# Graph block with two GCN layers: aggregation by the integer count matrix, the degree factors moved behind the rectifier, and a shorter norm and store tail

### What is the reference?

```python
def _layernorm(x, eps=1e-05): ...                    # over the features

h = maximum(_layernorm(x), 0)
# L0: h @ W + b, three diffusion steps with adj / row_sum, weighted sum, relu
x = x + L0(h)
h = maximum(_layernorm(x), 0)
# L1, with deg = number of edges into a node, norm = dinv[src] * dinv[dst]
def _gcn_conv(x, W, b):
    return segment_sum(x[src] * norm[:, None], dst) @ W + b
z  = relu(_gcn_conv(h, W1, b1))                      # D -> H
z  = _gcn_conv(z, W2, b2)                            # H -> D
zk = z.reshape(N, 8, 64)
zk = zk / maximum(sqrt(sum(zk * zk, axis=2)), 1e-12)
out = x + zk.reshape(N, D)
```

### Which lines change?

The first aggregation uses the integer counts `m_t`, which need one part, in place of `dinv[src] * m_t` in a high and a low part: 16 matmuls in place of 24, and the three VectorE operations, the ScalarE operation and the TensorE products that made the two parts are gone. The factor that is left out is positive, so it passes the rectifier: the hidden tiles carry `sqrt(deg)` times what they carried, their bias is seeded in the bank as `sqrt(deg) * b1` ahead of the matmuls (the first two tiles by ScalarE, the others by VectorE), and the result of W2 is scaled by `1 / deg` in place of `dinv`. ScalarE then reads a hidden tile once (rectified to `z_hi`) in place of twice. The seed of the output bank, `sqrt(deg) * b2`, is written by ScalarE late in the hidden loop in place of eight matmuls with one row. At the end, the norms start from ScalarE's reciprocal square root in place of square root and VectorE reciprocal; scaling and adding run as one VectorE operation for each group of 64 columns in the second half, and as ScalarE, GpSimd and VectorE operations in the first; two stores go out from ScalarE's queue and two from SyncE's.

```diff
-    WARM_NORM = 8, 6
+    WARM_NORM = 16, 8
...
-        ps_z = [ps[0], ps[1], ps[6]]
+        ps_z = [ps[4], ps[5], ps[6]]
-        ps_out = [ps[4], ps[5]]
+        ps_out = [ps[0], ps[1]]
...
# SyncE
-                    sp.dma_start(bias2[:], b2.rearrange("(o k) -> o k", o=1)).then_inc(bias2_in, 16)
-            for t in range(NT):
-                for k, at in enumerate(halves):
-                    sp.wait_ge(half_done[k], t + 1)
-                    sp.dma_start(out_rows[t][:, at], work[:, t, at]).then_inc(stored, 16)
+                    sp.dma_start(bias2[:], b2.partition_broadcast(P)).then_inc(bias2_in, 16)
+            for k, t, parts in ((1, 0, NG // 2), (0, 0, ADDS)):
+                sp.wait_ge(part_done[k][t], parts)
+                sp.dma_start(out_rows[t][:, halves[k]], work[:, t, halves[k]]).then_inc(stored, 16)
...
# ScalarE
-            nc.scalar.activation(ready[:], ones_r[:, 0:1].bitcast(F32), ACT.Sqrt).then_inc(table_ready, 1)
+            nc.scalar.activation(ready[:], ones_r[:, 0:1].bitcast(F32), ACT.Abs_reciprocal_sqrt).then_inc(table_ready, 1)
...
-            act.wait_ge(dinv_done, 1)
-            for t in range(NT):
-                nc.scalar.activation(dinv_eye[:, t, :], ident, ACT.Copy,
-                                     scale=dinv[:, t:t + 1]).then_inc(dinv_eye_done, 1)
+            act.wait_ge(deg_root_done, 1)
+            for t in range(NT):
+                nc.scalar.activation(root_eye[:, t, :], ident, ACT.Copy,
+                                     scale=deg_root[:, t:t + 1]).then_inc(root_eye_done, 1)
...
-            act.wait_ge(m_scaled_done, NT)
-            nc.scalar.activation(m_hi[:], ps_m, ACT.Copy).then_inc(m_hi_done, 1)
+            act.wait_ge(root_ps_done, 1)
+            nc.scalar.activation(root_bc[:], ps_root, ACT.Copy).then_inc(root_bc_done, 1)
             split_hi(3, 0)
-            act.wait_ge(deg_root_ps_done, 1)
-            nc.scalar.activation(root_row[:], ps_deg_root, ACT.Copy).then_inc(root_row_done, 1)
             act.wait_ge(bias1_ps_done, 1)
             nc.scalar.activation(bias1[:], ps_bias1, ACT.Copy).then_inc(bias1_done, 1)
+            act.wait_ge(q_lo_done, NT)
+            act.wait_ge(root_bc_done, 1)
+            act.wait_ge(bias1_done, 1)
+            for j in range(2):
+                nc.scalar.activation(ps_z[j][:, 0:N], root_bc[:], ACT.Copy,
+                                     scale=bias1[:, j:j + 1]).then_inc(z_first_seeded, 1)
             split_hi(3, 1)
...
-                nc.scalar.activation(ps_z[j % ZR][:, 0:N], ps_z[j % ZR][:, 0:N], ACT.Relu,
-                                     bias=bias1[:, j:j + 1]).then_inc(z_relu_done, 1)
                 if j >= ZR:
                     act.wait_ge(z_used, j - ZR + 1)
-                act.wait_ge(z_relu_done, j + 1)
-                nc.scalar.activation(z_hi[:, j % ZR, :], ps_z[j % ZR][:, 0:N], ACT.Copy).then_inc(z_hi_done, 1)
+                nc.scalar.activation(z_hi[:, j % ZR, :], ps_z[j % ZR][:, 0:N], ACT.Relu).then_inc(z_hi_done, 1)
...
+                if j in (11, 12):
+                    k = j - 11
+                    for t in range(NT):
+                        nc.scalar.activation(ps_out[k][:, t * HALF:(t + 1) * HALF], bias2[:, halves[k]], ACT.Copy,
+                                             scale=deg_root[:, t:t + 1]).then_inc(out_seeded, 1)
...
-                nc.scalar.activation(root[:, k], total[:, k], ACT.Sqrt, bias=tiny[:]).then_inc(root_done, 1)
+                nc.scalar.activation(inv[:, k], total[:, k], ACT.Abs_reciprocal_sqrt, bias=tiny[:]).then_inc(inv_done, 1)
+            act.wait_ge(factor_done[0], 1)
+            for t in range(NT):
+                for g in range(NG // 2):
+                    cols = slice(g * GROUP, (g + 1) * GROUP)
+                    nc.scalar.activation(temp[:, t, cols], ps_out[0][:, t * HALF + g * GROUP:t * HALF + (g + 1) * GROUP],
+                                         ACT.Copy, scale=factor[:, 0, t, g:g + 1]).then_inc(scaled_done, 1)
+            for k in (1, 0):
+                act.wait_ge(part_done[k][1], NG // 2 if k else ADDS)
+                act.dma_start(out_rows[1][:, halves[k]], work[:, 1, halves[k]]).then_inc(stored, 16)
...
# VectorE
-            for t in range(NT):
-                dve.wait_ge(dinv_ps_done, 1)
-                nc.vector.tensor_tensor(ps_m[:, t, :], ps_dinv, m_t[:, t, :].bitcast(F32),
-                                        ALU.mult).then_inc(m_scaled_done, 1)
-            dve.wait_ge(m_hi_done, 1)
-            dve.wait_ge(m_scaled_done, NT)
-            nc.vector.tensor_tensor(m_lo[:], ps_m, m_hi[:].bitcast(F32), ALU.subtract).then_inc(m_lo_done, 1)
+            dve.wait_ge(deg_done, NT)
+            nc.vector.reciprocal(inv_deg[:], deg[:]).then_inc(inv_deg_done, 1)
...
+            def z_seed(j):
+                nc.vector.tensor_scalar(ps_z[j % ZR][:, 0:N], root_bc[:], bias1[:, j:j + 1], None,
+                                        ALU.mult).then_inc(z_seeded, 1)
...
-                nc.vector.tensor_tensor(z_lo[:, j % ZR, :], ps_z[j % ZR][:, 0:N], z_hi[:, j % ZR, :].bitcast(F32),
-                                        ALU.subtract).then_inc(z_lo_done, 1)
+                nc.vector.scalar_tensor_tensor(out=z_lo[:, j % ZR, :], in0=ps_z[j % ZR][:, 0:N], scalar=0.0,
+                                               in1=z_hi[:, j % ZR, :].bitcast(F32), op0=ALU.max,
+                                               op1=ALU.subtract).then_inc(z_lo_done, 1)
+                if j + ZR < HT:
+                    dve.wait_ge(z_lo_done, j + 1)
+                    z_seed(j + ZR)
...
-            def inverse(k):
-                dve.wait_ge(root_done, k + 1)
-                return mine(nc.vector.reciprocal(inv[:, k], root[:, k]))
...
-            def scaled(k, t, n_before):
-                dve.wait_ge(dve_own, n_before)
-                nc.vector.tensor_tensor(
-                    temp[:, t, halves[k]].rearrange("p (g k) -> p g k", k=GROUP),
-                    factor[:, k, t].unsqueeze(2).broadcast_to([P, NG // 2, GROUP]),
-                    ps_out[k][:, t * HALF:(t + 1) * HALF].rearrange("p (g k) -> p g k", k=GROUP),
-                    ALU.mult).then_inc(scaled_done, 1)
...
+            def finished(k, t):
+                dve.wait_ge(factor_done[k], 1)
+                for g in range(NG // 2):
+                    cols = slice(k * HALF + g * GROUP, k * HALF + (g + 1) * GROUP)
+                    nc.vector.scalar_tensor_tensor(out=work[:, t, cols],
+                                                   in0=ps_out[k][:, t * HALF + g * GROUP:t * HALF + (g + 1) * GROUP],
+                                                   scalar=factor[:, k, t, g:g + 1], in1=x_sb[:, t, cols],
+                                                   op0=ALU.mult, op1=ALU.add).then_inc(part_done[k][t], 1)
+            limited(1, n1)
+            for t in range(NT):
+                finished(1, t)
+            dve.wait_ge(scaled_done, NG)
+            nc.vector.tensor_tensor(work[:, 1, halves[0]], temp[:, 1, halves[0]], x_sb[:, 1, halves[0]],
+                                    ALU.add).then_inc(part_done[0][1], ADDS)
...
# TensorE
-            pe.wait_ge(root_row_done, 1)
-            pe.wait_ge(bias2_in, 16)
-            for k, cols in enumerate(halves):
-                for t in range(NT):
-                    product(ps_out[k][:, t * HALF:(t + 1) * HALF],
-                            [(root_row[:, t * P:(t + 1) * P], bias2[:, cols])], start=t == 0, stop=False,
-                            skip_group_check=True)
+            pe.wait_ge(var2_done, 1)
             keep_warm(ps_b[1], WARM_NORM[1])
-            pe.wait_ge(m_lo_done, 1)
             for s in range(NT):
                 pe.wait_ge(h1_hi_done, s + 1)
-                for part in (m_hi, m_lo):
-                    for c in range(DT):
-                        product(ps_agg[c][:, 0:N], [(node_hi[:, s, c * P:(c + 1) * P], part[:, s, :])],
-                                start=s == 0 and part is m_hi, stop=False)
+                for c in range(DT):
+                    product(ps_agg[c][:, 0:N], [(node_hi[:, s, c * P:(c + 1) * P], m_t[:, s, :])],
+                            start=s == 0, stop=False)
                 for c in range(DT):
                     pe.wait_ge(h1_lo_done, 2 * s + c * P // HALF + 1)
-                    product(ps_agg[c][:, 0:N], [(node_lo[:, s, c * P:(c + 1) * P], m_hi[:, s, :])],
+                    product(ps_agg[c][:, 0:N], [(node_lo[:, s, c * P:(c + 1) * P], m_t[:, s, :])],
                             agg_ps_done if s == NT - 1 else None, start=False, stop=s == NT - 1)
...
+                pe.wait_ge(z_seeded, j - 1)
```

More of the change, by code:

```diff
@@ L125, in gnn_block @@
         h0t = temp[:].rearrange("p t d -> p (t d)").rearrange("p (c n) -> p c n", n=N)
-        root_row = sb("root_row", [1, N])
-        bias2 = sb("bias2", [1, D])
-        m_hi, m_lo = poly_hi, poly_lo
+        root_bc = sb("root_bc", [P, N])
+        bias2 = sb("bias2", [P, D])
```

(118 more changed lines are left out.)

3 lines of the change are left out of this document (removed).

### What does the profiler show before the change?

One profiled execution on the slowest core, in us unless ns is written; L12 is line 12 of the kernel. 1 busy time (PEld: TensorE's weight loads), 2 busy tenths in 40 slices (PEclk: granted clock), 3 DMA queues, 4 the chain that ended last, 5 costly groups with the idle time before them and its releaser, 6 DMA issues.

```text
span 98.5 us, 1561 instructions
## 1 busy us (share of the span) xinstructions
PE 84.1 (85%) x555; PEld 71.0 (72%) x555; DVE 42.9 (44%) x103; ACT 48.9 (50%) x106; POOL 49.1 (50%) x53
## 2 busy tenths in 40 slices
PE   5995579988989979999999999999999999998000
PEld 4673365742658656989999999999999999997000
DVE  5899990029871399850320111111011111126980
ACT  3207086016769842779986667773322233345300
POOL 5008800000999502999999999999940000000050
PEclk9999999999999996699999999999999999999985
DMA  2699600008947950019391920000000000000014
GB/s 37 139 366 411 233 0 7 0 7 276 385 187 243 408 205 0 0 40 366 57 366 58 330 77 0 0 0 0 0 0 7 0 0 0 0 0 0 0 53 160
DMA packets 6232, 10.88 MB, mean 110 GB/s; under 512 B 705, under 2 KB 1233, under 8 KB 6226
## 3 DMA queue, kind: packets, MB, share of 16 engines
q1 hardware_dynamic: 5938, 10.78, 31.6%
q10 hardware_dynamic: 288, 0.02, 0.2%
HBM read 10.27 MB, written 0.52 MB: 110 GB/s over the span
## 4 chain that ended last, share of the span: by engine, by line
PE 69%; DVE 15%; ACT 4%; POOL 4%; issue 2%; DMA 2%; DVEq 0%; ACTq 0%; POOLq 0%
PE bank L717 59%; PE bank L754 4%; DVE raw L515 4%; PE bank L798 2%; POOL shift L307 2%; POOL rstd L305 2%; DMA edge_i<-in_src 2%; PE bank L923 2%; DVE temp L695 1%; ACT work L370 1%; DVE s_adj L539 1%; DVE bank L588 1%; DVE stats L600 1%; ACT node_hi L441 1%; DVE poly_lo L592 1%
## 5 line engine op out<-in xcount | busy, mean ns | idle before, releaser
L313 POOL TENSOR_TENSOR wt_lo<-raw,wt_hi 128x512 fp32r<-128x512 f32 x32 | 40.2, 1316 | 12.5 <-DVE poly_lo L556 12.5
L643 DVE TENSOR_TENSOR z_lo<-bank,z_hi 128x256 fp32r<-128x256 f32 x16 | 6.8, 424 | 34.9 <-ACT z_hi L462 34.9
L357 ACT ACTIVATE wt_hi<-raw 128x512 fp32r<-128x512 f32 x32 | 18.2, 627 | 0.0
L717 PE MATMUL bank<-feat_hi,wt_hi 128*128 128x256 f32 x64 | 16.1, 284 | 0.2 <-ACT feat_hi L447 0.2
L717 PE MATMUL bank<-feat_hi,wt_lo 128*128 128x256 f32 x64 | 16.0, 283 | 0.0
L456 ACT ACTIVATE bank<-bank,bias 128x256 f32<-128x256 f32 x16 | 7.2, 447 | 17.1 <-PE bank L717 17.1
L717 PE MATMUL bank<-wt_hi,z_lo 128*128 128x256 f32 (+1 forms) x48 | 15.4, 320 | 0.0
L717 PE MATMUL bank<-wt_hi,z_hi 128*128 128x256 f32 (+1 forms) x48 | 15.3, 319 | 0.0
L717 PE MATMUL bank<-wt_lo,z_hi 128*128 128x256 f32 (+1 forms) x48 | 15.2, 318 | 0.0
L717 PEld LDWEIGHTS bank<-feat_hi,wt_hi 128*128 128x128 f32 x64 | 12.2, 191 | 0.4 <-issue 0.4
L717 PEld LDWEIGHTS bank<-feat_hi,wt_lo 128*128 128x128 f32 x64 | 12.3, 192 | 0.0
(11 more groups left out here) (123 smaller groups left out, 107.4 us busy)
## 6 DMA issues: line engine op xcount, KB each, us to landing
raw<-in_L_gnn_W SPq DMA_DIRECT2D x9, 1024.0 KB, 6.2
x_sb<-in_x SPq DMA_DIRECT2D x2, 256.0 KB, 3.9
out<-work SPq DMA_DIRECT2D x4, 128.0 KB, 1.8
z_sb<-in_L_gnn_b SPq DMA_DIRECT2D x1, 256.0 KB, 5.3
edge_i<-in_dst ACTq DMA_DIRECT2D x1, 17.0 KB, 1.7
edge_i<-in_src SPq DMA_DIRECT2D x1, 17.0 KB, 2.0
dw_sb<-_L_gnn_diffusion_weights ACTq DMA_DIRECT2D x1, 2.0 KB, 3.7
bias_rows<-in_L_gnn_b SPq DMA_DIRECT2D x1, 8.0 KB, 7.1
```

The source lines that it names most:

```text
L313: nc.gpsimd.tensor_tensor(wt_lo[:, slot[u], c, :], raw[:, u % RAW, c, :], wt_hi[:, slot[u], c, :].bitcast(F32), ALU.subtract).then_inc(lo_ ...
L357: nc.scalar.activation(wt_hi[:, slot[u], c, :], raw[:, u % RAW, c, :], ACT.Copy).then_inc(hi_done[u], 1)
L643: nc.vector.tensor_tensor(z_lo[:, j % ZR, :], ps_z[j % ZR][:, 0:N], z_hi[:, j % ZR, :].bitcast(F32), ALU.subtract).then_inc(z_lo_done, 1)
L717: last = nc.tensor.matmul(bank, stationary, moving, start=start and i == 0, stop=stop and i == len(terms) - 1, skip_group_check=skip_group ...
```

### How fast was the old version?

| what | value |
|---|---|
| time, median of 3 runs | 101.36 us (100.47 to 104.87) |
| the profiled execution's own time | 100.7 us |
| its span in the profile | 98.5 us |
| TensorE busy | 84.1 us (85%) |
| VectorE, ScalarE, GpSimd busy | 42.9, 48.9, 49.1 us |
| mean granted TensorE clock | 0.968 |

### What was expected?

The prediction took TensorE's 336 matmuls, 45.77 us from 42.98 us on, as the bound. A net 2.0 us ahead of them and 0.8 us at the end made 2.8 us off 100.7 us: 97.9 us, range 96.6 to 99.4 us.

### What happened to the run time?

Run time went down by 3.3%.

The changed kernel takes 97.67 us (median of 4 runs, 96.97 to 98.29) against 101.0 us of the kernel before (4 runs, 100.47 to 104.87). The ratio is 0.9666, with a 95% interval of 0.9609 to 0.9723: faster by 3.3%. A run of the kernel before at 104.87 us was disturbed and is left out of the ratio.

What follows compares the result with a forecast made beforehand.

Steps and rivals of the forecast that it cites:

- The main cause: Ahead of the second layer norm: VectorE no longer builds the scaled count matrix first, so the norm starts about 2.0 us earlier.
- The hidden stage as a constant: From 42.98 us on: TensorE's 336 matmuls stay at 45.77 us, with seeds and the single rectified read running beside them.
- The earlier start of the norm: Second layer norm, at 35.04 us before: starts about 2.0 us earlier without VectorE's work on the scaled count matrix.
- ScalarE's seeds would hold up only the first tile: ScalarE's root_bc and two seeds may give back 0.6 us for the first tile; VectorE's chain to the second doesn't wait.
- Fewer matmuls: First aggregation: 16 matmuls in place of 24 save about 0.4 us more, as VectorE's low parts then set its end.
- The clock, the term that was mis-sized: If TensorE's low-clock stretch comes as late as before, it reaches into the hidden loop and costs 0.3 to 0.8 us.
- net of 2.0 us for the middle: Norm and aggregation ahead of the hidden stage: 2.2 to 2.4 us gained, 0.3 to 0.8 us possibly lost to the clock.
- The end: Behind the hidden stage: shorter norm chain, scaling plus adding of the second half done once; last store issued 0.8 us earlier.
- a shorter norm chain: At the end: the norm chain loses a reciprocal and a wait, part of the 0.8 us expected there.
- a last store that no longer stands last of four in one queue: At the end: the last add began near 95.2 us, its store last of four in one queue; part of 0.8 us.
- the prediction's other saving: At the end: scaling plus adding of the second half is done once, part of the 0.8 us expected there.

### Why was the prediction nearly the measured time, and where a term was wrong?

The forecast was 97.9 us: 2.0 us off in the middle of the kernel and 0.8 us off at its end. The median came out at 97.67 us, with all four runs inside the forecast's range. The main cause was named rightly, but the closeness of the number is in part luck: no run took 97.67 us. Two took about 97.0 us and two 98.3 us, and the median falls between them.

**The main cause.** The kernel is faster because VectorE no longer makes the scaled count matrix (two multiplications, a subtraction, with a ScalarE copy between) ahead of the second layer norm. To price them, filler matmuls were added in TensorE's waits, so that its clock stays at 2.4 GHz. With the four operations put back, their result unused, this kernel took 99.03 us (99.02 to 99.08), and without them 97.12 us (97.01 to 97.24). A third kernel without them, which differs in its stores alone and was timed beside the first, took 97.22 us. So the four operations cost 1.8 to 1.9 us, more than half of the measured 3.3 us.

**The hidden stage as a constant.** The prediction said that the 336 matmuls behind the aggregation bound the kernel at 45.77 us and keep their length, with bias seeds beside them. This held: in every profile in which the clock was full at the stage's start, they took 45.77 to 45.79 us. In the profiled execution of the changed kernel, where it was low, they took 46.09 us. VectorE's 14 seeds (6.8 us busy) cost nothing, since it has room there.

**The earlier start of the norm.** Forecast about 2.0 us; the trace shows 35.04 to 33.04 us. The forecast that ScalarE's seeds would hold up only the first tile also held: ScalarE's first high part started at 35.92 us, some 0.3 us behind its data (the prediction allowed 0.6), and the aggregation's low parts waited for VectorE instead (TensorE idle for 1.08 us until 38.47).

**Fewer matmuls.** Forecast: 0.4 us more from 16 matmuls in place of 24, as VectorE's low parts would then set the aggregation's end. With the high pass doubled (24 again) the kernel took 97.62 us (97.59 to 97.65), against 97.12 us for 16 at the same full clock: 0.5 us. The size was right at 2.4 GHz, the reason only in part. VectorE's low parts paced the first tile's low pass, but TensorE set the end: in the changed kernel the last low part was ready at 37.94 + 1.85 = 39.79 us, and TensorE began the last pass at 40.32 us. What is saved is the second tile's four matmuls, 0.12 us each. (The 4.01 us that the prediction reads as 24 matmuls are 21 of them, up to the first bank that ScalarE could read.) In the profiled execution of the changed kernel this gain can't be seen: the stage from norm to hidden matmuls took 8.26 us there, and 7.94 us in the kernel before.

**The clock, the term that was mis-sized.** The prediction let a late low stretch cost 0.3 to 0.8 us, because it might reach into the hidden stage. The cost is larger, since it falls on the aggregation as well. The changed kernel's own runs are at 98.29 us with mean clocks of 0.967 and 0.970 and at 96.97 and 97.05 us with 0.979 and 0.989, 1.3 us apart. The rows of the profiled one (98.29 us) show, against the kernel with the gaps filled, 8.26 - 7.49 = 0.77 us between the norm's start and the hidden stage's and 0.32 us inside the hidden stage, 1.1 us together; the other 0.2 us is the norm's start, 33.04 against 32.85 us.

The kernel before pays almost nothing for such a stretch. Its clock was low from about 37.5 to 40.9 us, and until 40.38 us VectorE's norm chain set the pace. Behind that the first tile's low pass took 41.18 - 40.38 = 0.80 us. In the kernel with the gaps filled, at full clock, it took 39.01 - 38.28 = 0.73 us, as it waits for VectorE's low parts there too. First the rows of the kernel before (granted clock behind POOL's count, then the timeline), then those with the gaps filled:

```profile
37.00:38.00 1.00, 1.00 (x7) 0.56 (x6) 1.00 (x2) 0.41 (x1) 0.45 (x1) 0.73 0.00 0
...
40.00:41.00 1.00, 1.00 (x6) 0.79 (x5) 0.89 (x3) 0.97 (x2) 1.00 (x1) 0.56 0.00 0
...
40.38 0.96 PE L717 MATMUL bank<-poly_hi,node_lo 128*128 128x256 f32 x4
...
41.18 0.64 PE L717 MATMUL bank<-poly_hi,node_hi 128*128 128x256 f32 x4
```

```profile
38.28 0.90 PE L734 MATMUL bank<-m_t,node_lo 128*128 128x256 f32 x4
...
39.01 0.64 PE L734 MATMUL bank<-m_t,node_hi 128*128 128x256 f32 x4
```

The mean clock of a whole run doesn't show this stretch by itself, as it also counts the time behind TensorE's last matmul: from 92 to 94 us the granted clock was 0.78 in the changed kernel's profile and 0.50 in the one with the gaps filled.

In the changed kernel the clock was low from about 38.5 to 41.9 us, and from 38.47 us on TensorE was the engine that the rest waited for. So the prediction's net of 2.0 us for the middle (2.2 to 2.4 us less 0.3 to 0.8 us, which is 1.4 to 2.1 us, so it took nearly the upper end) came out at 1.36 us in the profiled execution and at 42.98 - 40.34 = 2.64 us with the gaps filled, and the median between the two pairs of runs lay close to the forecast.

The Trainium skill (TensorE: Matmul & The Clock Gate, "Part 1: The HAM clock gate") says that the gate passes a share of the clock's pulses according to how busy the array has been recently. The traces agree in part: in the changed kernel, with TensorE busy for 0.38 us of the microsecond from 37 to 38, the granted clock fell to 0.50 behind it; with fillers there (busy 1.00), it stayed at 1.00. But with the four VectorE and ScalarE operations put back and no fillers added, TensorE was idle for 1.99 us until 37.06 us, and the clock stayed at 1.00 in the profiled execution.

**The end.** Forecast 0.8 us; the stretch from the last aggregation's start on went from 9.75 to 8.81 us, 0.94 us less. With the old end put back the span grew by 0.9 us and the time by 1.1 us against runs at a like clock. The prediction gave as reasons a shorter norm chain and a last store that no longer stands last of four in one queue. VectorE did end 0.5 us earlier. By the rows this is the shorter chain ahead of the second half's scaling, from the last aggregation's start 94.24 - 88.75 = 5.49 us before and 91.83 - 87.39 = 4.44 us after, of which 0.7 us is the first half's scaling that went to ScalarE. Doing scaling and adding of the second half at once, the prediction's other saving, didn't make VectorE faster: eight fused operations took 1.63 us where the four of before took 1.42 us (94.24 to 95.66). The second reason is for the smaller part the two queues' doing: with all four stores in one queue, in the order in which their data is ready, the kernel took 97.22 us (97.17 to 97.34) against 97.12 us (97.01 to 97.24) with two, and by the profiles the end came 2.6 us behind VectorE's last operation with one queue, 2.4 us with two and 2.8 us with the old end. In the kernel before, the adds of the second half's two tiles ended right behind each other, and three stores were issued from about 95.3 us on, one about every 0.4 us, the last at 96.2 us, 0.6 us after its data; in the changed kernel the last was issued at 93.9 us, 0.1 us after its data. The Trainium skill (DMA: Bandwidth & Descriptors, "Issuing engines are not separate DMA queues") says that issuing from several engines saves only the issuing time; these two times agree.

**What stays open.** The three priced parts, 1.8 to 1.9, 0.5 and 0.9 to 1.1 us, make 3.2 to 3.5 us. From the kernel before to the one with filled gaps the profiled executions differ by 98.5 - 94.9 = 3.6 us: 2.19 us in the norm's start (35.04 to 32.85), 0.45 us from there to the hidden stage (7.94 to 7.49) and 0.96 us at the end (9.75 to 8.79). The medians differ by 3.8 us (100.88 and 97.12 us, timed side by side). The remaining 0.1 to 0.6 us wasn't isolated. Why the clock falls in some runs of a program and not in others is open too. With fillers none of twelve runs looks like one with the low stretch, but three of them were profiled; the kernel with 24 matmuls and no added filler shows none either (four runs within 0.06 us, one profiled).

### What carries over to other kernels?

A factor that is positive and per row passes a rectifier, so an integer matrix can stay in one part, and the work that made it fractional disappears; what that is worth is read from which engine's list stood between two stages (here VectorE's, 1.8 to 1.9 us), not from the matmuls that go away (0.5 us). When a stage in front of dense matmuls gets shorter, look at the granted clock again: a low stretch that cost 0.1 us behind another engine's chain can move onto matmuls that count (1.1 us here), and a few fillers placed in the new gap (here 13) are worth a trial. For the end of a kernel, the order of the stores and the moments at which the pieces of the output become ready deserve a look before a second queue, which was worth 0.1 to 0.2 us here.

### What was not expected of the hardware?

The clock fell with TensorE never idle for long: in the changed kernel the longest wait before the fall was 1.08 us, behind a stretch with half-empty microseconds. With the four operations put back and no fillers added, 1.99 us of idle until 37.06 us left the clock at 1.00 in the profiled execution, while two other runs of the same kernel had mean clocks of 0.949 and 0.955 and took 2 us more. The same program thus runs with and without the low stretch, and a single profile doesn't show which is usual.

The fused end isn't cheaper on VectorE by itself. Scaling and adding of one half of both tiles took it 0.75 + 0.75 us in the kernel before (two operations of 128x256 for each step, overlapping by 0.08 us), and 1.63 us as eight fused operations of 128x64 after. By the rows the end is shorter because ScalarE scales the other half meanwhile, in 1.74 us, and because the reciprocals are gone; the old end was put back only as a whole, so these shares weren't measured apart.
